# Where the weights of layer 1 of the quantised blocks are made from their codes

**Trace summary.** The page is one execution under the profiler, slowest core; times in us unless marked ns, Lnnn a source line. Parts: engine busy times, 40 slices in busy tenths (PEclk is TensorE's granted clock), DMA queues, the critical chain, the costliest instruction groups (busy, mean ns, idle before and its releaser), DMA issues. The chain is left out here.

```text
span 1768.5 us, 31296 instructions
## 1 busy us (share of the span) xinstructions
PE 1591.7 (90%) x13061; PEld 1248.8 (71%) x13061; DVE 948.3 (54%) x1708; ACT 663.2 (38%) x1001; POOL 296.4 (17%) x221
## 2 busy tenths in 40 slices
PE   6997868999369999999999999999997999994887
PEld 3455646888357878878787888878875787773565
DVE  3234565888325546455564546555466835424554
ACT  2223333777222434434253334435344222221443
POOL 0003113355210000000000000000003423314452
PEclk9998989999779999999999999999997999997899
DMA  9965034998440211203021221204003222122330
GB/s 356 366 209 187 13 146 171 348 358 335 161 112 1 75 39 52 62 20 95 1 76 39 63 52 38 76 20 99 2 5 128 84 96 73 61 87 69 107 107 24
DMA packets 91593, 195.04 MB, mean 110 GB/s; under 512 B 11303, under 2 KB 46759, under 8 KB 83134
## 3 DMA queue, kind: packets, MB, share of 16 engines
q1 hardware_dynamic: 87838, 181.84, 31.6%
q0 software_dynamic: 3040, 10.15, 1.5%
q10 hardware_dynamic: 576, 1.05, 0.2%
HBM read 181.82 MB, written 11.20 MB: 109 GB/s over the span
## 5 line engine op out<-in xcount | busy, mean ns | idle before, releaser
L1814 PE MATMUL cross_ps_r<-cross_T_hi,kv_wk_hi 128*128 128x400 f32 (+1 forms) x512 | 185.1, 361 | 15.2 <-ACT cross_keys L1610 9.7
L1701 DVE CUSTOM_DVE_ANT_0 cross_pr<-cross_ps_s,cross_mask 128x400 f32<-128x400 f32 (+2 forms) x256 | 134.5, 571 | 87.1 <-PE cross_ps_s L1834 86.6
L1814 PE MATMUL cross_ps_r<-cross_T_lo,kv_wk_hi 128*128 128x400 f32 (+1 forms) x512 | 178.4, 348 | 0.0
L1814 PE MATMUL cross_ps_r<-cross_T_hi,kv_wk_lo 128*128 128x400 f32 (+1 forms) x512 | 178.0, 348 | 0.0
L1823 PE MATMUL cross_ps_r<-kv_wv_hi,cross_T_hi 128*128 128x512 f32 (+1 forms) x416 | 170.1, 409 | 0.0
L1823 PE MATMUL cross_ps_r<-kv_wv_lo,cross_T_hi 128*128 128x512 f32 (+1 forms) x416 | 163.9, 394 | 0.0
L1823 PE MATMUL cross_ps_r<-kv_wv_hi,cross_T_lo 128*128 128x512 f32 (+1 forms) x416 | 163.8, 394 | 0.0
L1610 ACT ACTIVATE cross_keys<-cross_ps_r,cross_bk 128x400 f32<-128x400 f32 (+1 forms) x128 | 76.0, 595 | 226.5 <-PE cross_ps_r L1814 226.5
L1629 ACT ACTIVATE cross_pT<-cross_ps_r 128x512 f32<-128x512 f32 (+1 forms) x184 | 88.4, 514 | 161.4 <-PE cross_ps_r L1846 160.8
L1691 DVE TENSOR_TENSOR cross_vals<-cross_ps_r,cross_bv 128x512 f32<-128x512 f32 (+1 forms) x104 | 71.7, 689 | 144.0 <-PE cross_ps_r L1823 141.2
L1592 POOL TENSOR_SCALAR cross_mask<-cross_mask 128x1601 f32<-128x1601 int32 x8 | 16.2, 2024 | 713.4 <-DMA cross_mask<-in_mask 713.4
(11 more groups left out here) (350 smaller groups left out, 3193.6 us busy)
## 6 DMA issues: line engine op xcount, KB each, us to landing
moe_raw<-in_w SPq DMA_DIRECT2D x48, 1024.0 KB, 7.3
ctx_raw_T<-in_ctxT SPq DMA_DIRECT2D x24, 1024.0 KB, 14.2
kv_raw_T<-in_ctxT SPq DMA_DIRECT2D x48, 400.0 KB, 4.4
ctx_rows_first<-in_ctxN SPq DMA_DIRECT2D x8, 1024.0 KB, 10.2
att_raw_v<-in_a_wv SPq DMA_DIRECT2D x8, 1024.0 KB
att_raw_o<-in_a_wo SPq DMA_DIRECT2D x16, 512.0 KB, 4.4
kv_raw_T<-in_ctxT SPq DMA_DIRECT2D x16, 402.0 KB, 7.1
cross_mask<-in_mask SPq DMA_DIRECT2D x16, 400.2 KB, 4.8
```

Source lines behind the costliest of these rows:

```text
L1701: dve.tensor_tensor_reduce(pr[:, h, cols], ps_s[:, h, 0:CHV[c]], neg[:, cols], 1.0, LOW, ALU.add, ALU.max, cmax[:, h, c:c + 1]).then_inc(m ...
L1814: mm = pe.matmul(ps_r[:, at, 0:CHW[c]], w, t, start=(k == 0 and n == 0), stop=(k == KT - 1 and n == 2))
```

**Starting point.**

| what | value |
|---|---|
| median of 3 runs | 1770.89 us (1768.27 to 1771.68) |
| profiled execution, its own time | 1770.2 us |
| its span in the trace | 1768.5 us |
| busy share of the span | PE 90%, DVE 54%, ACT 38%, POOL 17% |
| TensorE's granted clock, 1626 to 1639 us (share of full speed) | 0.50 |
| 1639 to 1644 us | 0.50 |
| 1644 to 1649 us | 0.51 |
| 1649 to 1660 us | 1.00 |
| 1660 to 1700 us | 0.96 |
| 1700 to 1768 us | 0.90 |

**Task.**

```python
x = x + _L1_attn_ref(_layernorm(x), ...)
x = x + _L1_ffn_ref(_layernorm(x), qweights, scales, biases, lora_a, lora_b, ln_gamma, ln_beta)

def _dequant(q, scale):
    w = q.astype(jnp.float32) / 7.5 - 1.0
    return w * jnp.repeat(scale, GROUP, axis=1)

def _qlora_linear(x, q, scale, bias, la, lb):
    w = _dequant(q, scale)
    base = jnp.einsum('btd,od->bto', x, w) + bias
    lora = jnp.einsum('btr,or->bto', jnp.einsum('btd,rd->btr', x, la), lb)
    return base + lora
...
h = x
for blk in range(3):
    i0, i1 = (2 * blk, 2 * blk + 1)
    y = _qlora_linear(h, qweights[i0], ...)
    y = gelu(_layernorm(y, ...))
    h = _qlora_linear(y, qweights[i1], ...) + h
return h
```

**Change tried.** GpSimd no longer makes layer 1's codes into numbers at the end of its part of the norm's block. It does so as the first thing of its loop in the block of the six layers. The order of GpSimd's instructions stays as it was: `from_codes(1)`, `low(1)`, `from_codes(2)`, `low(2)`, and so on to `low(5)`. The loads, their place in SyncE's stream, and the code of all other engines are not changed.

```diff
             pool.wait_ge(pick_ready, 1)
             for l in range(LAYERS):
                 pool.tensor_copy(picks[:, l, :], pick[:, l:l + 1].to_broadcast([P, P])).then_inc(picks_ready, 1)
-            from_codes(pool, 1)
 
         norm(prefetch, None, early_pool)
...
-            for l in range(LAYERS - 1):
-                low(l + 1)
-                if l + 2 < LAYERS:
-                    from_codes(pool, l + 2)
+            for l in range(1, LAYERS):
+                from_codes(pool, l)
+                low(l)
```

**Estimate beforehand.** The prediction took the kernel between the norm and the six layers to be bound by GpSimd alone. It summed 1770.9 - 13.3 (earlier start) - 2 (clock) = 1755.6 us and predicted 1755.5 us, range 1752.5 to 1759.

**Effect.** The changed kernel takes 1759.69 us (median of 5 runs, 1758.11 to 1761.17) against 1770.89 us (5 runs, 1768.27 to 1773.31) of the kernel before. The profiled execution took 1758.82 us, its span is 1757.1 us.

A forecast was written before the change was run, and what follows sets the result against it.

The forecast's parts named there:

- The cause of the gain: Between norm and six layers: GpSimd's wait and work leave the block, so TensorE starts at 1625.8 instead of 1639.1, 13.3 us less.
- the passage from one block to the next: From VectorE's last norm instruction to TensorE's start in the layers: 0.8 us, after 0.78 us at the attention stage's norm.
- Layer 1 in time for its readers: Layer 1's scaled quarters: ready at about 1634.6 to 1638.3 us, their first reader, VectorE's addition, at 1637.6 or about 1635.4.
- at most some tenths would be lost: VectorE's first reading of layer 1's quarters: at most some tenths of a microsecond of waiting are left.
- the gain from the clock: Start of the layers: after a short hole, two rank products and most first-tile matmuls run at the upper level, about 2 us.
- falls in later gaps: Later gaps of the layers: the clock may fall elsewhere, a microsecond or two either way.

**Why the prediction was right in its direction and too large in its size.**

**The cause of the gain, right.** In the kernel before, GpSimd alone held the end of the norm's block: TensorE's first matmul of the layers came 14.11 us after VectorE had ended the norm. With GpSimd's part moved into the loop it came 1.14 us after it, 12.97 us less, and this is what made the kernel 11.2 us faster (1759.69 against 1770.89 us). With only the wait for the load put back it came 6.61 us after it and the kernel took 1761.79 us, so wait and work each held the block's end, for 5.5 and 7.5 us. The wait's share counted for less in the time: 2.1 us by the medians, 4.1 us in the profiled executions. The forecast had said 13.3 us, taking 0.8 us for the passage from one block to the next, from the same norm in the attention stage; it was 1.14 us. Why the passage is 0.35 us longer here was not tried.

**Layer 1 in time for its readers, right.** The prediction said that layer 1's weights would be ready when VectorE asks for them. They were: it began on the first two quarters at 1639.03 us and had waited for TensorE alone (0.35 us). The block's end did not wait for layer 1's transfers either: TensorE started at 1626.18 us, and GpSimd, which waits for them, at 1631.57.

**What failed first: GpSimd's work was counted as free once off the block's end.** The prediction asked only whether its results would be late, and said that at most some tenths would be lost. The sum has no term for what that work does to VectorE, which in the kernel before stood still during it and now forms layer 0's weights beside it. Two remainders took 3.60 us instead of 1.47, the bias 1.65 instead of 0.68, and the first tile's last matmul waited for them. With GpSimd started behind VectorE's bias, with nearly the same clock and nothing left out, that matmul came 9.19 us after the first one instead of 11.26: the collision costs 2.07 us. With GpSimd's work cut to 4 of 512 columns the instructions took 1.47 and 0.68 us again and the kernel 1755.76 us. Removing the collision by delay alone gains nothing in total (1759.10 us), since layer 1's weights then come late and 1.38 us are given back within layer 0; another 1.18 us go in longer steps of layers 1, 2 and 4.

Which instructions collide is plain from the rows. The remainders and the bias read two operands from SBUF and were held; the addition of the rank product, which reads one operand from PSUM, was not: with only the wait for the load put back, two such additions at 1634.52 us, beside GpSimd's products (1634.42 to 1640.28), took their usual 1.29 us. The Trainium skill, page "SBUF — State Buffer", section "Who interferes with whom", states that "A DVE instruction with two SBUF inputs contends with a GpSimd instruction that reads SBUF", and calls the port pair that the two share an exclusive lock. The trace of the changed kernel agrees: the third remainder, begun at 1632.09 us, let TensorE go on at 1634.07 us, 0.6 us after GpSimd's conversion had ended (1631.57 + 1.90 = 1633.47).

The sign of it stood in the trace of before. In its layer 2, a product of two columns on VectorE, which reads both operands from SBUF and takes 0.16 us when GpSimd rests, took up to 1.53 us across GpSimd's conversion:

```profile
1698.10 1.90 POOL L2028 TENSOR_SCALAR last_code<-last_code 128x2048 f32<-128x2048 int32 x1
...
1698.47 1.53 DVE L2166 TENSOR_TENSOR quant_part<-quant_part,quant_half 128x2 f32<-128x2 f32 x1
```

**What failed second: the gain from the clock was put too high.** The forecast took 2 us, from the attention stage, where TensorE reached its upper level (2.4 GHz, granted 1.00) 3.5 us into the block. It took the level to last through the rank products and most of the first tile. In the attention stage too it fell again, at about 1362 us, 6.8 us later. Here it reached the upper level already at the end of the norm's transposes, and fell to 0.50 (1.2 GHz) at about 1627 us, after an idle gap of 2.50 us and most of the first two rank products; it was at 1.00 again from about 1634 us. The gain was about half of the forecast: from the first matmul to the first tile's bias matmul it took 10.32 us before and 9.19 us with the collision taken away, 1.13 us, of which 0.95 are the first rank products (2.08 to 1.13 us). Spare transposes in the norm did not keep the level up either: it fell at about 1626 us all the same, and the second rank products took 2.63 us. Nor is the short gap enough for the gain. With GpSimd's work cut to 4 columns, which changes nothing until layer 1's load has landed, the gap was 2.50 us too, but the clock stayed at 0.50 until about 1636 us, the first rank products took 2.08 us as in the kernel before, and of the clock's gain 0.48 us was left (9.84 us against 10.32). That the changed kernel's profiled execution began at the upper level was in part chance.

**The sum as measured.** In the profiled executions, counted from VectorE's end of the norm to the first tile's bias matmul: 12.97 us from the earlier start, 1.13 from the clock, less 2.07 for the collision, make 12.03 us. The remaining layers take back 0.6 us net, mainly as the low clock set in earlier ahead of layer 1's second tile (four rank matmuls in 2.64 instead of 1.69 us, the step between two bias matmuls 10.77 instead of 9.90 us). That step was 9.87 to 9.90 us in the three profiled executions whose layers began at the lower level (the kernel before, the one with the conversion cut short, the one with the wait put back), and 10.77, 11.43 and 11.48 us in the three that began at the upper (the changed kernel, GpSimd held behind the bias, spare transposes). The prediction had allowed a microsecond or two either way for falls in later gaps. The clock may take back later most of what it gives at the start, 0.87 of 1.13 us here; with one trace of each kernel, that the one brings the other is not shown. Of the 15.3 us that were summed, 2.1 went to the collision, 0.9 was clock gain that never came, 0.3 went to the longer passage, and 0.6 to the later layers; that leaves 11.4 us, and the medians differ by 11.2.

**What to carry to other kernels.**

Look at which engine ends a block last and whether the next block needs it: here the one engine whose product was wanted only 12 us into the next block kept TensorE, VectorE and ScalarE waiting for 13 us. When its work is moved to run beside them, price two things: is the result in time, and which of the others' instructions will now overlap it. Search the trace for the same pairs of instructions already overlapping elsewhere and read their lengthened rows.

**What the runs showed of the hardware that was not expected.**

- VectorE and GpSimd held each other up: with GpSimd's conversion and four products beside it, each of three VectorE instructions waited about 1 us (3.60 for two and 1.65 us, against 1.47 and 0.68), and GpSimd's four products took 6.20 us instead of 4.92. The number of partitions did not matter: the bias of 6 lost as much (0.97 us) as a remainder of 128 (1.07 us).
- TensorE's granted clock can fall right behind an idle gap of 2.1 to 2.5 us while the engine has work again. It went from 1.00 to 0.50 some 0.9, 1.6 and 2.1 us after the block's first matmul (as its windows' means place it) in three kernels: the changed one, the one with GpSimd held behind the bias, and the one with spare transposes, which had held 1.00 since about 1619.4 us, 4.7 us ahead of that matmul.
